# Prologue of a fused attention and gated-step kernel: projections split into row halves and reordered behind the row maxima

### What does this kernel compute?

```
x = x + LN( attention(LN(x)) @ out_w.T + out_b )        # qkv = LN(x) @ W_w.T + W_b, softmax over all 2048 keys
z = LN(x)
f, i = sigmoid(z @ wf.T + in_c @ uf.T + bf), sigmoid(z @ wi.T + in_c @ ui.T + bi)
g = tanh(z @ wc.T + in_c @ uc.T + bc)
c = f * in_c + i * g
x = x + LN( tanh(z @ wo.T + c @ uo.T + bo) )
```

### What was edited?

- Pair 0's projections of keys and queries chunks 1 to 3 and of both value units go through `unit_half`, two halves of 64 rows, each half behind a maximum product (numbers 0, 5, 7, 9, 12 of the 16, and the one after each). Chunk 0 stays a product over 128 rows.
- A transpose waits for one normalised tile, not for the chunk's four; the transposes of chunks 2 and 3 stand behind maximum products 1 and 2 and use other PSUM banks.
- Chunk 3 is normalised by ScalarE. VectorE computes the shift for it behind the first reduction.
- The identity is loaded behind the second chunk of x, the weights behind the third.
- Each row of maxima goes by one DMA, where two went.
- Among the eight maximum products of block 1 the score steps 0 to 2 stand behind numbers 1, 3 and 5 (before: 3, 4 and 5); low parts 0 and 1 behind reductions 3 and 5 (before: 4 and 5).
- GpSimd works the low parts of all four chunks ahead of the values.

```diff
...
     NSTAT = 6
-    halves = [u for u in plan.units[len(plan.first):] if u[0] in ("keys_queries", "value", "out")]
+    halves = [u for u in plan.units[1:] if u[0] in ("keys_queries", "value", "out")]
     halves = {u: i + 1 for i, u in enumerate(halves)}
...
             return 2 - 2 * (i % 2)
-        XT = (0, 6, 7, 6)
+        XT = (0, 1, 4, 5)
         def bank(c, second):
...
                     sp.wait_ge(scores_ready, 2 * T * (k - 1))
-                for e in range(2):
-                    sp.dma_start(max_rows[k % 2][e * DH:e * DH + 1, :].bitcast(F32)
-                                 .rearrange("a (t q) -> a t q", q=P),
-                                 minus_max[4 * e:4 * e + 4, :].bitcast(F32)).then_inc(max_in, 16)
+                sp.dma_start(max_rows[k % 2][0:P:DH, :].bitcast(F32).rearrange("e (t q) -> e t q", q=P),
+                             minus_max[:, :].bitcast(F32)).then_inc(max_in, 16)
             def gather_sums(k):
...
                 sp.dma_start(x_first[:, 4 * c:4 * c + 4, :], x_tiles[:, 4 * c:4 * c + 4, :]).then_inc(x_in[c], 16)
-                if c == 0:
+                if c == 1:
                     sp.dma_start(ident[:, :], ident_in).then_inc(ident_in_sem, 16)
-            sp.dma_start(wp[:, :], w_pair[0]).then_inc(wp_in, 16)
+                if c == 2:
+                    sp.dma_start(wp[:, :], w_pair[0]).then_inc(wp_in, 16)
             sp.dma_start(wo[:, :], w_out[0:P, :]).then_inc(wo_in, 16)
             sp.dma_start(vec[:, :], vecs).then_inc(vec_in, 16)
-            sp.wait_ge(rows_set, 2)
+            sp.wait_ge(rows_set, 3)
             row_in(0)
...
             nc.gpsimd.memset(minus_half[:, :], -0.5).then_inc(half_set, 1)
-            for i in range(2):
-                nc.gpsimd.memset(max_rows[i][:, :].bitcast(F32), 0.0).then_inc(rows_set, 1)
+            nc.gpsimd.memset(max_rows[1][:, :].bitcast(F32), 0.0).then_inc(rows_set, 1)
             nc.gpsimd.memset(ones[:, :].bitcast(F32), 1.0).then_inc(rows_set, 1)
+            nc.gpsimd.memset(max_rows[0][:, :].bitcast(F32), 0.0).then_inc(rows_set, 1)
             set_values(0)
...
                                             staged[0][:, hi, cols].bitcast(F32), ALU.subtract).then_inc(first_lo, 1)
-            for c in range(3):
+            for c in range(4):
                 first_lows(c)
...
                 value_lo(0, h)
-            first_lows(3)
             pool.wait_ge(first_lo, 8)
...
                 for j, (part, at) in enumerate(((KH, BK), (QH, BQ))):
-                    act.wait_ge(aux_full, 2 * u + (j + 1 if p == 0 else 2))
+                    act.wait_ge(aux_full, 2 * u + (j + 1 if p == c == 0 else 2))
                     nc.scalar.activation(staged[p % 2][:, part, c * CH:(c + 1) * CH], ps[:, a + j, :], ACT.Identity,
...
                 nc.scalar.copy(values_hi[p % 2][:, :, 8 * h:8 * h + 8, 0:DH], both_heads(h)).then_inc(v_hi, 1)
+            def first_hi(c, j):
+                unit = ("keys_queries", 0, c)
+                part, at = ((KH, BK), (QH, BQ))[j]
+                act.wait_ge(aux_full, full(unit))
+                nc.scalar.activation(staged[0][:, part, c * CH:(c + 1) * CH], ps[:, aux(unit) + j, :], ACT.Identity,
+                                     bias=wp[:, at:at + 1]).then_inc(stage_hi, 1)
             def turned(c):
...
             keys_queries_hi(0, 0)
-            for c in range(1, 4):
-                turned(c)
+            turned(1)
             for j in range(2):
                 first_whole(0, j)
+            act.wait_ge(x_in[3], 16)
+            act.wait_ge(first_shift, 1)
+            for t in range(12, 16):
+                nc.scalar.activation(xn_first[:, t, :], x_first[:, t, :], ACT.Identity, scale=rstd[:, t:t + 1],
+                                     bias=minus_shift[:, t:t + 1]).then_inc(x_normed[3], 1)
             for c in range(1, 4):
-                keys_queries_hi(0, c)
+                first_hi(c, 0)
+                if c == 1:
+                    turned(2)
+                    turned(3)
+                first_hi(c, 1)
                 for j in range(2):
...
                     u, a = number["value", 0, h], aux(("value", 0, h))
-                    act.wait_ge(aux_full, 2 * u + j + 1)
+                    act.wait_ge(aux_full, 2 * u + 2)
                     nc.scalar.copy(values_full[:, 8 * h + 4 * j:8 * h + 4 * j + 4, :].rearrange("p t d -> p (t d)"),
                                    ps[:, a + j, :]).then_inc(aux_free, 1)
-            for h in range(2):
-                value_hi(0, h)
+            value_hi(0, 0)
+            value_hi(0, 1)
             for g in range(3):
...
                 if k > 0:
-                    ve.wait_ge(max_in, 32 * k)
+                    ve.wait_ge(max_in, 16 * k)
                 else:
...
                                             ALU.add).then_inc(y_ready, 1)
-            for c in range(5):
-                if c < 4:
-                    ve.wait_ge(x_in[c], 16)
-                    moments_of(XLN, c, lambda j: x_first[:, 4 * c + j, :])
-                if c > 0:
-                    normalise(XLN, c - 1, xn_first, lambda j: x_first[:, 4 * (c - 1) + j, :])
+            def first_moments(c):
+                ve.wait_ge(x_in[c], 16)
+                moments_of(XLN, c, lambda j: x_first[:, 4 * c + j, :])
+            def first_norm(c):
+                ve.wait_ge(rstd_ready[XLN], c + 1)
+                for t in range(4 * c, 4 * c + 4):
+                    nc.vector.tensor_scalar(xn_first[:, t, :], x_first[:, t, :], moments[:, t, 0:1], rstd[:, t:t + 1],
+                                            ALU.subtract, ALU.mult).then_inc(x_normed[c], 1)
+            first_moments(0)
+            first_moments(1)
+            first_norm(0)
+            first_moments(2)
+            first_norm(1)
+            first_moments(3)
+            first_norm(2)
             ve.wait_ge(wp_in, 16)
...
                                         AX.X, ALU.max).then_inc(first_free, 1)
+                if i == 0:
+                    ve.wait_ge(rstd_ready[XLN], 4)
+                    nc.vector.scalar_tensor_tensor(out=minus_shift[:, 12:16], in0=moments[:, 12:16, 0], scalar=-1.0,
+                                                   in1=rstd[:, 12:16], op0=ALU.mult, op1=ALU.mult).then_inc(first_shift, 1)
             ve.wait_ge(first_free, T)
...
                 chunk_of_max(1, i)
-                if i in (4, 5):
-                    lo_step(i - 4)
+                if i in (3, 5):
+                    lo_step(i // 2 - 1)
             def k_last(q):
...
                 if n % T == 0:
-                    pe.wait_ge(max_in, 32 * (g // T + 1))
+                    pe.wait_ge(max_in, 16 * (g // T + 1))
+                    if g == 0:
+                        pe.wait_ge(rows_set, 3)
                 twin(ones, max_rows[g // T % 2], False, True)
...
                         pe.wait_ge(wp_in, 16 * (p + 1))
+                    if p == 0:
+                        pe.wait_ge(xnT_ready, 2 if unit == ("keys_queries", 0, 1) else 4)
                 count = {"keys_queries": 1, "value": 4, "out": 2}[kind]
...
                     pe.wait_ge(first_free, i - 1)
-                elif i == 1:
-                    pe.wait_ge(xnT_ready, 1)
                 max_product(first_banks(i), first_full, 0, 0, t, c)
-            def first_part(kind, c, j):
-                u, a = number[kind, 0, c], aux((kind, 0, c))
-                if j == 0:
-                    wait_banks(u)
-                if kind == "keys_queries":
-                    pe.wait_ge(xnT_ready, 4 if c == 1 else c + 1)
-                    w = (WK, WQ)[j]
-                    nc.tensor.matmul(ps[:, a + j, :], wp[:, w:w + P], xnT[:, c * CH:(c + 1) * CH],
-                                     start=True, stop=True).then_inc(aux_full, 1)
-                else:
-                    for i in range(4):
-                        t = 8 * c + 4 * j + i
-                        ins = nc.tensor.matmul(ps[:, a + j, i * P:(i + 1) * P], xnT[:, t * P:(t + 1) * P],
-                                               wp[:, WV:WV + P], start=True, stop=True)
-                    ins.then_inc(aux_full, 1)
             def first_turn(c):
-                pe.wait_ge(normed[XLN], c + 1)
                 if c == 3:
-                    pe.wait_ge(xnT_ready, 2)
-                turn4(ps[:, XT[c], :], lambda j: xn_first[:, 4 * c + j, :]).then_inc(xT_full, 1)
+                    pe.wait_ge(aux_free, 2)
+                elif c == 2:
+                    pe.wait_ge(aux_free, 1)
+                for j in range(4):
+                    pe.wait_ge(x_normed[c], j + 1)
+                    ins = nc.tensor.transpose(ps[:, XT[c], j * P:(j + 1) * P], xn_first[:, 4 * c + j, :], ident[:, :])
+                ins.then_inc(xT_full, 1)
             pe.wait_ge(ident_in_sem, 16)
...
             pe.wait_ge(wp_in, 16)
-            for j in range(2):
-                first_part("keys_queries", 0, j)
+            pe.wait_ge(xnT_ready, 1)
```

(32 more changed lines are left out.)

### What does the profiler show before the change?

One profiled execution on the slowest core, in us unless ns is written; L12 is line 12 of the kernel. 1 busy time (PEld: TensorE's weight loads), 2 busy tenths in 40 slices (PEclk: granted clock), 3 DMA queues, 4 the chain that ended last, 5 costly groups with the idle time before them and its releaser, 6 DMA issues.

```text
span 1488.1 us, 31208 instructions
## 1 busy us (share of the span) xinstructions
PE 1459.4 (98%) x12693; PEld 1270.7 (85%) x12693; DVE 1377.9 (93%) x1483; ACT 1157.9 (78%) x1185; POOL 195.4 (13%) x143
## 2 busy tenths in 40 slices
PE   6999999999999999999999999999999999999997
PEld 3698998889988899888989899887888889999775
DVE  7899999999999999999999999999999999999877
ACT  4687877877787777878878787787788777887884
POOL 6100110011100010001100011000110001100142
PEclk9899999999999999999999999999999999999999
DMA  1002222112222211222210222211222220132221
GB/s 41 8 2 8 8 16 9 8 5 15 8 9 10 9 12 5 9 10 9 16 7 4 10 9 16 8 7 5 15 9 9 10 8 5 7 60 10 9 9 29
DMA packets 19551, 17.28 MB, mean 12 GB/s; under 512 B 10128, under 2 KB 15760, under 8 KB 19408
## 3 DMA queue, kind: packets, MB, share of 16 engines
q1 hardware_dynamic: 19408, 15.28, 19.7%
HBM read 5.71 MB, written 1.05 MB: 5 GB/s over the span
## 4 chain that ended last, share of the span: by engine, by line
PE 95%; DVE 3%; issue 1%; POOL 1%; ACT 0%; DMA 0%; SPq 0%; DVEq 0%; ACTq 0%
PE ps L813 47%; PE ps L783 32%; PE ps L855 8%; PE ps L920 6%; DVE chunk_max L603 1%; PE ps L946 1%; DVE xn L570 0%; DVE chunk_max L733 0%; DVE stats L559 0%; POOL rstd L327 0%; PE ps L951 0%; DMA x_first<-in_x_dram 0%; ACT probs L440 0%; PE ps L777 0%; POOL var_eps L324 0%
## 5 line engine op out<-in xcount | busy, mean ns | idle before, releaser
L440 ACT ACTIVATE probs<-ps 128x1024 f32<-128x1024 f32 x512 | 525.8, 1027 | 240.9 <-PE ps L783 240.9
L627 DVE TENSOR_TENSOR probs_lo<-probs,probs_hi 128x1024 fp32r<-128x1024 f32 x512 | 647.0, 1264 | 67.4 <-ACT probs_hi L447 56.5
L603 DVE TENSOR_REDUCE chunk_max<-ps 128x2 f32<-128x1024 f32 x496 | 603.2, 1217 | 1.5 <-PE ps L855 1.3
L447 ACT CAST probs_hi<-probs 128x1024 fp32r<-128x1024 f32 x512 | 537.7, 1050 | 16.6 <-ACT probs L440 0.4
L783 PE MATMUL ps<-staged 64*128 64x512 f32 x3072 | 480.2, 403 | 1.9 <-ACT probs L440 1.9
L813 PE MATMUL ps<-probs_hi,values_hi 64*128 64x512 f32 x2040 | 459.0, 404 | 0.6 <-ACT numer L523 0.4
L813 PE MATMUL ps<-probs_hi,values_lo 64*65 64x512 f32 x2040 | 445.5, 390 | 0.0
L813 PE MATMUL ps<-probs_lo,values_hi 64*128 64x512 f32 x2040 | 445.3, 389 | 0.0
L783 PEld LDWEIGHTS ps<-staged 64*128 64x128 f32 x3072 | 323.3, 185 | 46.2 <-ACT probs L440 11.6
L813 PEld LDWEIGHTS ps<-probs_lo,values_hi 64*128 64x128 f32 x2040 | 235.3, 184 | 54.9
L813 PEld LDWEIGHTS ps<-probs_hi,values_hi 64*128 64x128 f32 x2040 | 234.2, 184 | 23.2 <-issue 4.9
(11 more groups left out here) (103 smaller groups left out, 493.0 us busy)
## 6 DMA issues: line engine op xcount, KB each, us to landing
recip<-recip SPq DMA_DIRECT2D x31, 256.0 KB, 11.1
wp<-in_w_pair_dram SPq DMA_DIRECT2D x8, 257.0 KB, 2.7
x_first<-in_x_dram SPq DMA_DIRECT2D x4, 256.0 KB, 4.3
max_rows<-minus_max SPq DMA_DIRECT2D x64, 2.0 KB
out_dram<-xn SPq DMA_DIRECT2D x4, 256.0 KB, 2.3
ffn<-in_w_ffn_dram SPq DMA_DIRECT2D x1, 832.0 KB, 12.9
wo<-in_w_out_dram SPq DMA_DIRECT2D x8, 64.0 KB, 2.0
sums<-numer SPq DMA_DIRECT2D x31, 4.0 KB, 2.0
```

What stands on the lines that cost most here:

```text
L440: nc.scalar.activation(probs[:, g % 2, :].rearrange("p (b c) -> p b c", c=CH), ps[:, SC:SC + 2, :], ACT.Exp, scale=SCALE).then_inc(probs_r ...
L447: nc.scalar.copy(probs_hi[:, g % 4, :], probs[:, g % 2, :]).then_inc(hi_ready, 1)
L603: nc.vector.tensor_reduce(chunk_max[:, k % 2, :, t, c], ps[:, a:a + 2, :], AX.X, ALU.max).then_inc(aux_free, 2)
L627: nc.vector.tensor_tensor(probs_lo[:, g % 4, :], probs[:, g % 2, :], probs_hi[:, g % 4, :].bitcast(F32), ALU.subtract).then_inc(lo_ready, 1)
```

### How long did it take before?

| | |
|---|---|
| median of three timed runs | 1492.47 us |
| the profiled execution, its own time | 1490.11 us |
| its span in the profile | 1488.1 us |
| mean granted TensorE clock | 0.993 |
| busy share of the span: TensorE, VectorE, ScalarE, GpSimd | 98%, 93%, 78%, 13% |

### What did the forecast say?

TensorE bounds the main loop's rounds, unchanged, so the prologue decides how soon they begin. Gains 1.3 + 2.3 + 0.5 = 4.1 us, part of the last perhaps lost: 1492.47 - 3.9, 1488.6 us predicted, range 1486.2 to 1491.6.

### Did it help?

The edit hardly moved the run time (-0.39%).

The kernel after takes 1485.55 us (median of 5 runs, 1485.22 to 1487.44), against 1492.47 us (median of 5 runs, 1489.78 to 1493.52) for the kernel before on the same chip. The ratio of the runs is 0.9961, with a 95% interval of 0.9950 to 0.9973: faster by 0.39%, which is 5.8 us of 1492.47; the medians by themselves differ by 6.9 us. The spans of the two profiled executions, 1488.1 and 1483.8 us, differ by 4.3 us. The profiled execution of before (1490.11 us) lies 2.4 us under the median of its runs, that of after (1485.55 us) at its median, so the traces show the smaller difference. In 25 later runs of before the median was 1491.08 us.

What follows compares the result with a forecast made beforehand.

Steps and rivals of the forecast that it cites:

- the start: Prologue up to the first maximum product: earlier chunk transfer 0.5 us, tile-by-tile transposes 0.75, fewer transposes ahead; about 1.3 us gained.
- the 16 row-maximum steps: Block 0's maxima: with halves a step fits 1.3 us or less instead of 1.48, VectorE becomes the bound; gain about 2.3 us.
- the entry into the main loop: From fold to rounds: VectorE nearly always busy; one DMA for the row and earlier scores take some idle, gain 0.5 us.
- The sizes of a step: Among block 0's maxima: VectorE 1.22 us per reduction, product among halves 0.23, projection half 1.13, step 1.3 or less.
- The step that failed: From the fold to the rounds: TensorE's clock of 0.50 to 0.76 remains and costs little, since VectorE leads.
- The way to the other side: Among the maxima: clock falls to 0.50, nine or ten steps take about 2.5 us, kernel about 1496 us; chance of slower 0.07.

### Why was the prediction right, and where it was off?

The prediction said 1488.6 us, 3.9 us faster, from three gains: 1.3 us at the start, 2.3 in the 16 row-maximum steps, 0.5 at the entry into the main loop. The direction was right, and so were the first two places; the traces show 1.44, 2.63 and 0.62 us, and 4.3 us at the end of the span. The third agrees in size only, as said below. By the ratio of the runs the gain is 5.8 us (interval about 4.0 to 7.5 us); the median of the changed kernel, 1485.55 us, lies 0.65 us below the lower end of the stated range, 1486.2.

**The main cause.** The largest part of the gain is that 64-row products took the place of 128-row ones among the row maxima. Where a projection over 128 rows stood behind a maximum product, as behind ten of the 16, the two took 1.05 and 0.42 us on TensorE, 1.48 a step, and VectorE, which needs 1.15 us a step, waited. In halves of 64 rows, like the maximum products, they take 0.86 and 0.23 us (seen in the stage itself in the kernel with the last norm back on VectorE), and VectorE becomes the bound: first reduction to fold went from 22.08 to 19.45 us. With the 128-row projections put back alone, at the same places, it took 21.51 us. So about 2.06 of the 2.63 us are the halves', and the rest is the order. Timeline of the kernel before, then of the changed one in its loop (PEld is the weight load, PE the product):

```profile
22.37 0.30 PEld L946 LDWEIGHTS ps<-xnT,wp 128*128 128x128 f32 x2 [0.24 <-issue]
22.37 1.13 PE L946 MATMUL ps<-xnT,wp 128*128 128x512 f32 x2
```

```profile
48.60 0.19 PEld L847 LDWEIGHTS ps<-probs_lo,values_hi 64*128 64x128 f32 x2
48.83 0.40 PE L847 MATMUL ps<-probs_lo,values_hi 64*128 64x512 f32 x2
```

With 128 rows the load starts together with its product, so its time is added; with 64 rows it starts 0.23 us ahead, while the product before is still running. This agrees with a rule of the Trainium skill, "TensorE: Matmul & The Clock Gate", section "The mechanism": a weight load overlaps a running product only if it goes to another row group. The sizes fit too: 0.19 us less for a maximum product and 0.19 less for a projection, beside weight loads of 0.18 to 0.19 us each. No run separates this from another cost of changing between 64 and 128 rows.

**The start** was taken as 0.5 us from an earlier transfer and 0.75 from transposing tile by tile. The first transpose came 1.41 us sooner, 0.67 from the one and 0.74 from the other. With the old loads and waits alone, the first reduction came 2.31 us later and the fold 2.59: what is lost at the start is lost at the fold. Some 0.65 us of the 2.31 are not the edit's, since two kernels with the new start also had their first reduction that much later, in executions where TensorE's first products ran slower.

**The sizes of a step.** The prediction gave VectorE 1.22 us a reduction and a half 1.13 us. The 1.22 is the length of one instruction, and reductions that stand back to back overlap: they take 1.15 us each in the chain of waits. The 1.13 is a half that TensorE began after a wait for VectorE; the same chain of the kernel before has, for a half right behind another product:

```profile
54.60 0.86 PE ps L920 x4
```

Also, 1.13 and 0.23 add up to 1.36 us and not to "1.3 us or less". The measured steps were 1.09 us with a half of keys or queries and up to 1.39 with a half of a value unit. The prediction left about 1.5 us of VectorE's 3.9 us of idle time. But 1.04 of the 3.9 were the wait for the first product, ahead of this stage; inside it, 2.9 us fell to 0.5. Both errors are about 1 us and cancel, so that the forecast of 2.3 us came within 0.3 of the measured 2.63 is in part luck.

**The step that failed** is "the clock of 0.50 to 0.76 there remains and costs little, since VectorE leads". In the kernel before, TensorE idles after 32 us, and the clock is 0.50 from 34 to 44 us and 0.51 again from 48 to 51. When TensorE was kept busy there with products that nobody reads, the clock held 1.00, the way from the fold to the fifth exponential shortened from 19.39 to 17.70 us, and the median fell by 2.8 us with half the scatter. VectorE leads in its share, but of the 2.37 us that it waits in this stretch 1.96 are waits for products made at clock 0.50, and 0.70 were left with the clock held. The loop behind is bound by TensorE: in one execution with the old loads and waits, it began at 0.50 and its first two pieces took 4.27 us in place of 2.51. Nor did the low clock remain: in the changed kernel it is back at 1.00 by 44 us and the loop begins at full clock.

Low clocks at the entry are a likely part of the gain beyond the 4.3 us of the traces. In 25 later runs the kernel before had mean granted clocks of 0.991 to 0.994, and took 1491.08 to 1492.81 us at 0.991 and 1489.38 to 1490.24 at 0.994; the changed kernel had 0.994 to 0.996. In which stretch the clock was low in the runs that were not traced stays open, so that part is argued, not shown.

**The way to the other side** was that TensorE, no longer full among the maxima, would lose its clock there: nine or ten steps at 2.5 us in place of 1.48, 1496 us in all. (By these terms and the gains of 4.1 us it would be 1497.5 to 1498.6.) It exists, but small. The changed kernel itself kept 1.00. In one execution of the changed kernel with unread products added further on, the clock fell to a mean of 0.57 between 20 and 24 us, and the stage took 21.26 us in place of 19.45. It came back within a few steps: 1.8 us, not ten.

**Parts that brought nothing, or are not shown to.** The last norm on ScalarE brought nothing: with it back on VectorE, first reduction, fold and fifth exponential stood within 0.03 us of the changed kernel's. VectorE had 1.83 us to spare there. The early scores and the single transfer of the row stand against 0.62 us between the traces, and 1.35 us with both undone alone, at a lower clock; but executions with both in place took from 18.18 to 20.53 us for this stretch. With unread products added to both, and so at full clock, the kernel before took 17.70 us and the changed one 18.85. Of this difference 1.1 us is one low part on VectorE that now runs beside a copy of GpSimd and takes 2.33 us in place of 1.23.

### What carries over to other kernels?

Between 64-row products, give TensorE 64-row products: one 128-row product between two pairs cost 0.19 us itself and 0.19 on its neighbour. Read what a step costs from the chain of waits, not from the mean length of an instruction, and from a row whose neighbours are those of the new place. When work is moved forward, look at what the other engines do then. Where an engine idles ahead of a stage that it will bound, look at the clock with which it enters: here cheap products in its idle time gained 2.8 us in the kernel before, and nothing in the changed kernel, whose loop began at full clock without them.

### What did the runs show of the hardware?

- A low part on VectorE (128x1024) takes 1.21 to 1.23 us, and longer while GpSimd's copy of 128x2048 runs: 1.40 us with 0.3 us of it beside the copy, 1.98 to 2.00 with 0.9, and 2.33 with 1.2. While the copy runs, the low part hardly gets on.
- The granted clock falls and rises differently from one kernel to the next even where their code is the same up to that point: two kernels whose work agrees up to the last maximum product of block 0 had 1.00 and 0.57 between 20 and 24 us. The Trainium skill, "TensorE: Matmul & The Clock Gate", section "What's actually happening", says that the monitor's window runs free of the kernel's start; the traces agree in so far as the same code met a change of clock in one execution and none in the other.
- At the start the row of the clock says 1.00 while the products run slower. The four records of the first 128-row projections took 3.45 us in the changed kernel and 3.75 in four of the others, where two such records take 1.05 us later on. The first reduction came at 13.79 us in the changed kernel and at 14.18 to 14.49 in three kernels with the same start.
- The main loop is not quite the same length each time. Timeline of the changed kernel, and of the one with the last norm on VectorE, 1188 to 1195 us:

```profile
1188.76 1.16 PE L957 MATMUL ps<-wp,xnT 64*128 64x128 f32 x16 [0.37 <-DVE chunk_max L619]
...
1193.18 1.03 ACT L440 ACTIVATE probs<-ps 128x1024 f32<-128x1024 f32 x1 [2.85 <-PE ps L815]
```

```profile
1188.15 1.05 PE L949 MATMUL ps<-wp,xnT 64*128 64x128 f32 x15
...
1192.57 1.03 ACT L440 ACTIVATE probs<-ps 128x1024 f32<-128x1024 f32 x1 [2.21 <-PE ps L807]
```

In the first, a projection waits 0.37 us for a reduction to free its banks, in the second it does not; the same exponential starts 0.61 us apart. From the fifth exponential to the end the eight traces took 1430.4 to 1431.8 us. So single executions differ by up to 1.4 us behind the prologue, and a change of that size in the prologue is read from the starts in the trace.
